# Largest value by token: one of four heads spread by VectorE, the mask scaled once, spreads counted on two semaphores

**Trace summary.** How to read it: one execution, slowest core, us unless ns; L and a number is a source line. 1 busy time by engine, 2 the same in 40 slices (tenths; PEclk the granted TensorE clock), 3 DMA queues, 4 the chain that set the end, 5 groups by cost and what they waited for, 6 DMA issues and landing times. The chain is left out here.

```text
span 27253.3 us, 491046 instructions
## 1 busy us (share of the span) xinstructions
PE 23361.7 (86%) x190703; PEld 10379.9 (38%) x190704; DVE 25006.6 (92%) x23993; ACT 19254.4 (71%) x25707; POOL 2495.3 (9%) x1536
## 2 busy tenths in 40 slices
PE   2679999999999999999999999999999999944483
PEld 2443333333333333333333333333333333323483
DVE  8875999999999999999999999999999999994435
ACT  1668777777777777777777777777777777736710
POOL 0004883000000000000000000000000000005600
PEclk6899999999999999999999999999999999976655
DMA  2000000000000000000000000000000000001104
GB/s 91 15 17 2 7 7 7 7 6 7 13 7 7 7 6 7 7 6 6 13 7 7 7 6 7 7 7 13 7 7 7 6 7 7 7 5 17 15 10 152
DMA packets 409727, 375.60 MB, mean 14 GB/s; under 512 B 185732, under 2 KB 367504, under 8 KB 405712
## 3 DMA queue, kind: packets, MB, share of 16 engines
q1 hardware_dynamic: 340498, 312.44, 3.6%
q0 software_dynamic: 49024, 10.52, 0.5%
q10 hardware_dynamic: 17984, 21.50, 0.2%
HBM read 188.60 MB, written 155.66 MB: 13 GB/s over the span
## 5 line engine op out<-in xcount | busy, mean ns | idle before, releaser
L1717 ACT ACTIVATE z<-psum 128x1024 f32<-128x1024 f32 x10684 | 10852.2, 1079 | 1359.7 <-PE psum L1453 1339.6
L1453 PE MATMUL psum<-z,net 64*64 64x512 f32 (+1 forms) x99136 | 11155.4, 602 | 155.5 <-ACT z L1717 116.8
L1616 DVE TENSOR_TENSOR arena<-arena 128x1024 f32<-128x1024 f32 (+17 forms) x5824 | 10361.4, 1779 | 429.9 <-ACT arena L1713 381.4
L1617 DVE TENSOR_TENSOR arena<-arena 128x1024 f32<-128x1024 f32 (+17 forms) x5824 | 10357.9, 1778 | 0.0
L1717 ACT ACTIVATE cst<-psum 128x1024 f32<-128x1024 f32 x5316 | 5754.0, 1082 | 649.0 <-PE psum L1453 641.7
L1453 PE MATMUL psum<-cst,net 64*64 64x512 f32 (+1 forms) x49344 | 5874.4, 602 | 99.1 <-ACT cst L1717 64.5
L1453 PEld LDWEIGHTS psum<-z,net 64*64 64x64 f32 (+1 forms) x99136 | 2817.4, 125 | 6637.0 <-issue 6501.9
L1447 PE MATMUL psum<-rows,arena 128*128 128x256 f32 x8192 | 2063.4, 409 | 1083.7 <-ACT arena L1713 1003.4
L1976 POOL DMA_INDIRECT arena<-table_d,arena x752 | 776.5, 1033 | 20757.1 <-DVE arena L1900 20543.8
L1453 PEld LDWEIGHTS psum<-cst,net 64*64 64x64 f32 (+1 forms) x49344 | 1403.1, 125 | 3320.1 <-issue 3253.7
L1447 PEld LDWEIGHTS psum<-rows,arena 128*128 128x128 f32 x8192 | 1633.4, 204 | 1705.8 <-issue 1029.8
(11 more groups left out here) (252 smaller groups left out, 13455.0 us busy)
## 6 DMA issues: line engine op xcount, KB each, us to landing
y_d<-ys SPq DMA_DIRECT2D x256, 256.0 KB
arena<-y_d SPq DMA_DIRECT2D x64, 1024.0 KB, 5.5
arena<-in_x SPq DMA_DIRECT2D x34, 512.0 KB, 5.1
x<-in_x SPq DMA_DIRECT2D x65, 256.0 KB
xnt_d<-arena SPq DMA_DIRECT2D x32, 512.0 KB, 3.1
hk_d<-arena SPq DMA_DIRECT2D x32, 512.0 KB, 4.3
arena<-hk_d SPq DMA_DIRECT2D x4, 4096.0 KB, 12.6
rows<-xnt_d SPq DMA_DIRECT2D x64, 256.0 KB
```

The source lines that it names most:

```text
L1453: last = nc.tensor.matmul(bank[to:to + width, to_bank, :], b.net[rr, first:first + width], flat[rr, chunk * BANK:(chunk + 1) * BANK], star ...
L1616: nc.vector.tensor_tensor(hi_out, hi_in, lo_in, ALU.max)
L1617: return nc.vector.tensor_tensor(lo_out, hi_in, lo_in, ALU.min)
L1717: last = nc.scalar.activation(flat, bank, ACT.Abs)
```

**Old kernel.**

| | us |
|---|---|
| timed, median of 3 | 26997.71 |
| timed, lowest to highest | 26994.03 to 27003.58 |
| profiled execution, span | 27253.3 |
| in it, the loop of `segment_max` | 24637 to 25903 |
| busy over the span: PE, DVE, ACT, POOL | 23361.7, 25006.6, 19254.4, 2495.3 |

**Computes.**

```python
src = jnp.concatenate([edge_index[0], loops])
dst = jnp.concatenate([edge_index[1], loops])
a_src = (h * att_src).sum(-1)
a_dst = (h * att_dst).sum(-1)
e = jax.nn.leaky_relu(a_src[src] + a_dst[dst], negative_slope=0.2)
e_max = jax.ops.segment_max(e, dst, num_segments=M)
ee = jnp.exp(e - e_max[dst])
```

**Change tried.** VectorE scales the mask by -1e30 after making it. ScalarE spreads three of the heads (twelve operations a slot, without the scale), and VectorE the fourth, in one operation over all four edge columns. VectorE does so for all four slots at the head of a round, before the first reduction; each of these waits for its slot's gather, its mask and the turn of the round before. The spreads are counted on two semaphores over all slots, one for ScalarE's and one for VectorE's, in place of one for each slot.

```diff
--- before.py
+++ after.py
@@ -1857,9 +1857,10 @@
     setup_in, counted_ready = sem("max_setup_in"), sem("max_counted_ready")
     word_in, store_out = of_slots("word_in"), of_slots("gathered_out")
     got_in = of_slots("got_in")
-    spread_ready, turned = of_slots("spread_ready"), of_slots("turned")
+    spread_ready, turned = sem("max_spread_ready"), of_slots("turned")
     best_ready = [sem(f"max_best_ready{n}") for n in range(2)]
     source_ready, other_ready, topped = sem("max_source_ready"), sem("max_other_ready"), sem("max_topped")
+    other_made, last_head_ready = sem("max_other_made"), sem("max_last_head_ready")
     sorted_c = b.sorted_d.rearrange("(c p q) o -> c p (q o)", p=P, q=EQ)
 
     def chunk(view, c):
@@ -1901,11 +1902,23 @@
                 dve.wait_ge(source_ready, i * N + (s + 1))
                 nc.vector.tensor_tensor(other[s], b.iota.unsqueeze(1).broadcast_to([P, EQ, P]),
                                         low[s].unsqueeze(2).broadcast_to([P, EQ, P]),
-                                        ALU.not_equal).then_inc(other_ready, 1)
+                                        ALU.not_equal).then_inc(other_made, 1)
+                dve.wait_ge(other_made, i * N + (s + 1))
+                nc.vector.tensor_scalar(other[s], other[s], MASKED, None, ALU.mult).then_inc(other_ready, 1)
+
+            def spread_last_head(i, s):
+
+                dve.wait_ge(other_ready, i * N + (s + 1))
+                dve.wait_ge(turned[s], i)
+                dve.wait_ge(got_in[s], (i + 1) * (16 * EQ))
+                h = HEADS - 1
+                nc.vector.tensor_tensor(spread[s][:, h], other[s], got[s][:, :, h:h + 1].broadcast_to([P, EQ, P]),
+                                        ALU.add).then_inc(last_head_ready, 1)
 
             dve.wait_ge(setup_in, 64)
             rounds = dve.value_load(loops_i[0:1, 1:2], min_val=1, max_val=MOST)
 
+            dve.sem_inc(last_head_ready, N - 1)
             for s in R:
                 take_apart(0, s)
             t = Tally(dve, counted_step)
@@ -1917,12 +1930,14 @@
             dve.wait_ge(counted_ready, 1)
             with dve.Fori(0, rounds) as i:
                 for s in R:
+                    spread_last_head(i, s)
+                for s in R:
                     dve.wait_ge(turned[s], i + 1)
                     tile = dve.value_load(tiles_i[0:1, bass.ds(i * N + s, 1)], min_val=0, max_val=TILES - 1)
                     nc.vector.tensor_reduce(best[s], psum[:, 4 * (s % 2):4 * (s % 2) + 4, :], AX.X,
                                             ALU.max).then_inc(best_ready[s % 2], 1)
 
-                    dve.wait_ge(spread_ready[s], i + 1)
+                    dve.wait_ge(spread_ready, (i + 1) * N + s)
                     dve.wait_ge(got_in[s], (i + 1) * (16 * EQ))
                     take_apart(i + 1, s)
                     dve.wait_ge(best_ready[s % 2], i * (N // 2) + (s // 2 + 1))
@@ -1932,6 +1947,7 @@
 
         @block.scalar
         def _(act):
+            act.sem_inc(spread_ready, N - 1)
             act.wait_ge(setup_in, 64)
             rounds = act.value_load(loops_i[0:1, 1:2], min_val=1, max_val=MOST)
             with act.Fori(0, rounds) as i:
@@ -1940,11 +1956,11 @@
                     act.wait_ge(turned[s], i)
                     act.wait_ge(got_in[s], (i + 1) * (16 * EQ))
                     act.sem_inc(b.settled[4], 1)
-                    for h in range(HEADS):
+                    for h in range(HEADS - 1):
                         for q in range(EQ):
                             last = nc.scalar.activation(spread[s][:, h, q, :], other[s][:, q, :], ACT.Identity,
-                                                        bias=got[s][:, q, h:h + 1], scale=MASKED)
-                    last.then_inc(spread_ready[s], 1)
+                                                        bias=got[s][:, q, h:h + 1])
+                    last.then_inc(spread_ready, 1)
 
         @block.tensor
         def _(pe):
@@ -1952,7 +1968,8 @@
             rounds = pe.value_load(loops_i[0:1, 1:2], min_val=1, max_val=MOST)
             with pe.Fori(0, rounds) as i:
                 for s in R:
-                    pe.wait_ge(spread_ready[s], i + 1)
+                    pe.wait_ge(spread_ready, (i + 1) * N + s)
+                    pe.wait_ge(last_head_ready, (i + 1) * N + s)
 
                     pe.wait_ge(best_ready[s % 2], i * (N // 2) + s // 2 if s >= 2 else i * (N // 2))
                     for h in range(HEADS):
@@ -1969,7 +1986,8 @@
                 for s in R:
                     pool.wait_ge(source_ready, i * N + (s + 1))
 
-                    pool.wait_ge(spread_ready[s], i)
+                    pool.wait_ge(spread_ready, i * N + s)
+                    pool.wait_ge(last_head_ready, i * N + s)
                     pool.wait_ge(store_out[s], i * 16)
                     pool.sem_inc(b.settled[1], 1)
                     for q in range(EQ):
```

**Effect.** The edit cost 1.1% of the run time.

The changed kernel takes 27307.38 us (27303.49 to 27308.59), the kernel before 26995.87 us beside it: 311.5 us more, a ratio of 1.0113 with a 95% interval of 1.0099 to 1.0128. The recorded execution of the changed kernel is one of its timed runs (27307.57 us) and spans 27305.9 us; so recorded and timed executions need not differ as they did for the kernel before.

The account below looks back on a forecast made before the run. GpSimd's gathers were taken to bound the search stage: 47 x (20.9 + 6.0) = 1264 us against 47 x 21.2 = 996, some 240 us more after an idle allowance, giving 27235 us, range 27010 to 27310.

Parts of the forecast that it names:

- The mechanism: VectorE's fourth spread waits for the round's last gather, and the next round's first gather waits behind it, 6 us a round.
- gathers are the floor of this stage: Search for the largest value by token: GpSimd's gathers, 771.4 us busy plus 212.4 us of issue, 20.9 us a round.
- taking a quarter of ScalarE's operations off buys nothing: Same search: ScalarE works 921.8 us, below the gathers' floor, so removing a quarter of sixteen operations a slot shortens nothing.
- VectorE's 12 us wait in the first profile is not in the timed runs: VectorE's late reduction, idling GpSimd 5.90 us a round (277 us in all), belongs to profiled execution; timed rounds take about 21 us.
- this wait stood before the round's first slot, behind the round's last gather: In the old kernel's profile VectorE reduced the round's first slot only 2.6 us after the last gather was issued.
- the change writes a wait of some 6 us into each of the 47 rounds: Between rounds: 1.7 us landing, 0.7 spread, 2.3 reduction, about 1.3 to the gather, 6 us in all.
- VectorE's added work beside the gathers was put at nothing: Scaling the mask costs at most 0.7 us a slot, hidden beside gathers of 5.2 us a slot.
- The allowance of 28 us for idle time that the timed runs already had: Taken off the stage's sum, 1264 us against 996, for idle time in the old kernel's timed runs, leaving some 240 us.
- The strongest rival: VectorE's delay is in the timed runs too and coincides with the new wait, leaving 27000 us; unchanged had 0.14, faster 0.04.

**Why the prediction was right, and which of its steps missed.**

The main cause of the 311 us is the order of VectorE's program. All four spreads of a round stand ahead of its first reduction, and the fourth needs the round's last gather. The next round's first gather needs words that VectorE takes apart only behind that reduction. Before, GpSimd gathered for the next round while the last slots of this one were still worked on; now it idles about 6 us between rounds, from its last issue until the landing, the spread, the reduction and the take-apart are done. The wait put into the old kernel alone, with no other edit, took 27254.98 us against 26997.47: 257.5 us of the 311. The changed kernel with the same operations, but spread only one slot ahead of the reductions, took 27075.31 us: 232 us came back by order alone. The mechanism was forecast, the amount less well: some 240 us were forecast and 311.5 measured, and the range held it by 2.6 us only, which owes something to luck, as two terms of the sum were off.

Point by point:

- **That gathers are the floor of this stage: right.** In a recording of the old kernel that is as long as its timed runs, the gathers run without a break for 1006 us, 21.4 us a round; the prediction took about 21.2.
- **That taking a quarter of ScalarE's operations off buys nothing: right.** ScalarE's busy time in the stage fell from 893.9 us (in that recording) to 679.3, and its idle time grew from 140.1 us to 655.8, 652.9 of them for gathers.
- **That VectorE's 12 us wait in the first profile is not in the timed runs: right; the prediction laid it to the profiled execution, and being recorded is not what makes it.** The unchanged kernel, recorded again, spans 26999.4 us with its time at 27001.09, and has no such wait. The delay was one of that single execution. The clue that gave the right baseline was that the profile's span stood 256 us above the timed median. What caused it stays open.
- **That this wait stood before the round's first slot, behind the round's last gather: wrong.** Counted from the first of the 188 reductions in that trace, the one that waits up to 12.55 us is in every round the second slot's, and the gather ahead of it is the last of the next round's first slot. The change's wait stands one slot earlier. The sum took only the length of the idle time, so it is not touched.
- **That the change writes a wait of some 6 us into each of the 47 rounds: right in size.** There are 46 such waits, between the rounds, of 5.58 to 6.92 us, 274.4 us in all. One of 6.41 us is made up of 2.3 us until the landing (1.7 were forecast), 0.7 in the spread, 2.3 in the reduction and 1.1 to the gather. With 229.0 us of waits between the old kernel's gathers in that recording and 493.0 us after, idleness grew by 264 us.
- **The step that was mis-sized: VectorE's added work beside the gathers was put at nothing.** The scaling was called hidden there, and the spreads outside the chain had no term. They aren't free there. The gathers themselves got longer: 1083 ns on the average in the changed kernel against 1016 with the wait alone, which is 50.0 us over 752 gathers and matches the 52.4 us between the two times. In that recording of the old kernel it was 1032 ns, so the whole growth in gathers against it is 38 us.
- **The allowance of 28 us for idle time that the timed runs already had: wrong.** The old kernel has next to none beyond the 0.30 us between issues (five waits of up to 0.9 us). Without it the prediction's sum, 47 rounds of gathers and 6.0 us of wait less 47 rounds of the old kernel, gives 268 us of the 311, near the 264 us by which idleness grew; the 38 us of longer gathers make it 306. Measured, 264 and 38 us make the 302.9 us by which the time from the first gather to the last grew (1006.0 to 1308.9 us). The spans of these two recordings differ by 306.5 us; the 4 us left over were not placed.

The strongest rival, that the timed runs already held the wait and the change would cost nothing, failed with the same test: the wait put in alone would then have been free.

How the gathers grow shows in four places of the changed kernel's timeline: a gather at 25250.85, wholly beside a reduction from PSUM, took 1.00 us; one at 25276.62, beside ScalarE's spreads and a store, with only the end of a reduction and two operations on 128x4 of VectorE's, took 0.99 us; one at 25259.45, issued 0.05 us after a spread of 0.69 us began, took 1.51 us; and one at 25269.98, begun 0.17 us into a scaling of 0.43 us, took 1.13 us.

```profile
25250.76 2.29 DVE L1937 TENSOR_REDUCE arena<-psum 128x4 f32<-128x2048 f32 x1 [0.56 <-issue]
25250.85 1.00 POOL L1994 DMA_INDIRECT arena<-table_d,arena  x1 [0.30 <-issue]
...
25259.40 0.69 DVE L1915 TENSOR_TENSOR arena<-arena 128x512 f32<-128x512 f32 x1 [3.12 <-DMA arena<-table_d,arena]
...
25259.45 1.51 POOL L1994 DMA_INDIRECT arena<-table_d,arena  x1 [0.30 <-issue]
...
25269.81 0.43 DVE L1907 TENSOR_SCALAR arena<-arena 128x512 f32<-128x512 f32 x1
25269.98 1.13 POOL L1994 DMA_INDIRECT arena<-table_d,arena  x1 [6.41 <-DVE arena L1901]
...
25276.58 3.61 ACT L1961 ACTIVATE arena<-arena 128x128 f32<-128x128 f32 x12 [7.06 <-DMA arena<-table_d,arena]
25276.62 0.99 POOL L1994 DMA_INDIRECT arena<-table_d,arena  x1 [0.30 <-issue]
25276.62 0.35 SPq L1887 DMA_DIRECT2D gathered_d<-arena  x1
```

The whole stage bears this out: the 402 gathers of the changed kernel that overlap no mask, scaling or spread of VectorE's last 0.99 to 1.01 us each, and all that the 752 gathers take beyond that, some 64 us, lies in those that do. The old kernel has some 26 us of it, beside its masks.

The extra 0.51 us is a little less than the 0.64 us that the spread still had to run. The page "SBUF — State Buffer" of the Trainium skill, section "Who interferes with whom", says that a VectorE instruction with two SBUF inputs contends with a GpSimd instruction that reads SBUF, and that one with at most one SBUF input, outside the two-port modes, doesn't. A gather here reads its row numbers from SBUF, and the trace agrees with both: 1.51 us beside a spread, whose mask and gathered values both lie in SBUF, and 1.00 us beside a reduction out of PSUM. The scaling has one input in SBUF; whether it ran in such a mode no row shows, but it took 0.43 us where the mask of the same shape took 0.69. That the growth of the gathers comes from this sharing is argued from such overlaps; no run took the overlap alone away.

**What to carry to other kernels.**

When work is moved to an engine whose program also releases the next round's loads, ask what each moved operation waits for: here a wait placed ahead of the releasing operation was paid in every round, though the operation that waited took only 0.69 us. The same operations cost 311 us with all spreads at the head of the round and 78 us with each spread one slot ahead. Before pricing a wait in a profile, compare the profile's span with the timed median, and look for the stage that holds the difference.

**What the runs showed of the hardware.**

An issue of an indirect gather from GpSimd takes 1.00 us with 0.30 us to the next, and it stretched to 1.51 us while VectorE worked on two operands in SBUF; the data landed 2.3 to 3.8 us after the issue began by the changed kernel's trace (median 2.5). One recorded execution of the unchanged kernel had VectorE, TensorE and ScalarE late in every round while gathers ran, some 256 us in all, and another recording of the same program had none of it.
